# Binary 3x3 convolution block: the opening runs four images' first convolutions on both sets of banks by turns

### Which function is being tuned?

```python
P = w1.shape[0]                                   # 128
x_act, x_idle = (x[:, :P], x[:, P:])
residual = x_act
out = bn(bconv3x3(x_act, w1, stride=1), ...)      # signs of x and of w, 3x3, padding 1
out = hardtanh(out + residual)
x_idle = x_idle + move0_bias
out = channel_shuffle(concatenate([out, x_idle]))
x_act2, x_idle2 = (out[:, :P], out[:, P:])
residual = x_act2
out = bn(bconv3x3(x_act2, w2, stride=1), ...)
out = hardtanh(out + residual)
x_idle2 = x_idle2 + move1_bias
out = channel_shuffle(concatenate([out, x_idle2]))
```

### Which lines change?

The opening is written out. Seven convolutions in a fixed order, `OPENING`, take the two sets of banks by turns: the first convolutions of images 0 to 3, the second ones of images 0 and 1, then the first of image 4. Each waits for the sum of the convolution two places before it, which had the same banks; `buffers` now also gives whose semaphores that sum raises. The steady order begins at image 4. The 8-matmul runs on zeros between convolutions are gone, and the run ahead of the first convolution has 32 instead of 24. ScalarE adds the constant to the passed channels one or two at a time in other places, from turn 0 on, and GpSimd's stores follow that order. VectorE takes the signs of the second weights after packing image 1.

```diff
@@ -39,8 +39,7 @@
 AHEAD_AT_START = 5
 PASS_AT_START = 4
 PASS_TURN = 6
-WARM_UP = 24
-WARM_GAP = 8
+WARM_UP = 32
 FILL = 12
@@ -50,12 +49,12 @@
 PARAMS = 12
-def steps(fori, unroll, head, turns, count=IMAGES + 3):
-    for c in range(head):
+def steps(fori, unroll, head, turns, count=IMAGES + 3, skip=0):
+    for c in range(skip, head):
         yield 0, c
     with fori(0, turns) as it:
         for c in range(head, head + unroll):
@@ -91,15 +90,21 @@
     return n + 1 + half + (n - (IMAGES - 2) if in_halves(n) else 0)
+OPENING = ((0, 0), (0, 1), (0, 2), (0, 3), (1, 0), (1, 1), (0, 4))
 def buffers(k, n):
+    if isinstance(n, int) and (k, n) in OPENING:
+        at = OPENING.index((k, n))
+        return at % 2, *((OPENING[at - 2][0], OPENING[at - 2][1] + 1) if at >= 2 else (0, 0))
     if k == 1 and isinstance(n, int) and n == IMAGES - 2:
-        return 0, IMAGES
+        return 0, 0, IMAGES
     if k == 1 and is_last(n):
-        return 1, IMAGES - 2
-    return k, n
+        return 1, 1, IMAGES - 2
+    return k, k, n
 def high_slot(it, c):
@@ -111,7 +116,7 @@
 PASS_HEAD_LOADS = {c: (c + PASS_AT_START - 1,) for c in (1, 2, 3, 4)}
 PASS_LOADS = {5: (8,), 6: (9,), 7: (10,), 9: (11,), 10: (12,), 11: (13,)}
 PASS_LAST_LOADS = {5: (8, 9), 6: (10, 11), 7: (12, 13)}
-PASS_HEAD_ADDS = {1: (0, 1), 2: (2, 3), 3: (4, 5)}
+PASS_HEAD_ADDS = {0: (0,), 1: (1,), 2: (2, 3), 3: (4, 5)}
 PASS_ADDS = {4: (6,), 5: (7,), 7: (8,), 8: (9,), 9: (10,), 11: (11,)}
 PASS_LAST_ADDS = {4: (6,), 5: (7,), 7: (8, 9), 8: (10, 11), 9: (12, 13)}
@@ -397,21 +402,56 @@
             nc.vector.tensor_tensor(high_add, bias[:, 0:1], par[:, MOVE1:MOVE1 + 1], ALU.add).then_inc(s_params, 1)
             dve.wait_ge(s_params, 1)
+            scale_lower(1)
+            pack(0, 1, reused=False)
             take_signs(1)
-            for it, c in steps(dve.Fori, MAIN_SLOTS, head=4, turns=3):
+            def take_second(it, c, reused=True):
+                n = image(it, c)
+                slot, turn = main_slot(it, c)
+                dve.wait_ge(mix_in[slot], turn * 16 + 16)
+                dve.wait_ge(clipped[0], n + 1)
+                take_upper(1, main[slot], thresh, n, reused)
+                take_lower(1, main[slot], thresh, n, reused)
+                pack(1, n)
+            def clip_first(it, c):
+                n = image(it, c)
+                clip(0, main[main_slot(it, c)[0]][:, :], (low_summed, n), (up_summed, n))
+            sum_low(0, main[0], 0)
+            sum_up(0, main[0], 0)
+            scale_lower(2)
+            pack(0, 2)
+            clip_first(0, 0)
+            sum_low(0, main[1], 1)
+            sum_up(0, main[1], 1)
+            clip_first(0, 1)
+            scale_lower(3)
+            pack(0, 3)
+            sum_low(0, main[2], 2)
+            sum_up(0, main[2], 2)
+            take_second(0, 0, reused=False)
+            clip_first(0, 2)
+            sum_low(0, main[3], 3)
+            sum_up(0, main[3], 3)
+            take_second(0, 1)
+            scale_lower(4)
+            pack(0, 4)
+            sum_low(1, main[0], 0)
+            sum_up(1, main[0], 0)
+            for it, c in steps(dve.Fori, MAIN_SLOTS, head=4, turns=3, skip=4):
                 now, leaving, before, last, ahead = (image(it, c + d) for d in (0, -1, -2, -3, 1))
                 if leaving is not None:
-                    clip(0, main[main_slot(it, c - 1)[0]][:, :], (low_summed, leaving), (up_summed, leaving))
+                    clip_first(it, c - 1)
                 if before is not None:
-                    slot, turn = main_slot(it, c - 2)
-                    dve.wait_ge(mix_in[slot], turn * 16 + 16)
-                    dve.wait_ge(clipped[0], before + 1)
-                    take_upper(1, main[slot], thresh, before, reused=last is not None)
-                    take_lower(1, main[slot], thresh, before, reused=last is not None)
-                    pack(1, before, reused=last is not None)
+                    take_second(it, c - 2)
                 if last is not None:
                     tile = main[main_slot(it, c - 3)[0]]
                     if in_halves(last):
@@ -481,35 +521,47 @@
             pe.wait_ge(s_chain, 1)
             keep_busy(WARM_UP)
             pe.wait_ge(s_signs[0], 1)
-            for it, c in steps(pe.Fori, 1, head=3, turns=IMAGES - 3):
+            for n in range(4):
+                pe.wait_ge(packed_ready[0], n + 1)
+                if n >= 2:
+                    pe.wait_ge(up_summed[0], n - 1)
+                taps(0, n, 0, 2)
+                if n >= 1:
+                    take_off(0, n - 1)
+                taps(0, n, 2, TAPS - 2).then_inc(conv_ready[0], 1)
+            pe.wait_ge(s_signs[1], 1)
+            for n in range(2):
+                pe.wait_ge(packed_ready[1], n + 1)
+                pe.wait_ge(up_summed[0], n + 3)
+                taps(1, n, 0, 4)
+                if n == 0:
+                    take_off(0, 3)
+                else:
+                    take_off(1, 0)
+                taps(1, n, 4, TAPS - 4).then_inc(conv_ready[1], 1)
+            for it, c in steps(pe.Fori, 1, head=5, turns=IMAGES - 5, skip=4):
                 now, before, last = (image(it, c - d, 1) for d in (0, 2, 3))
                 if now is not None:
+                    by, users = buffers(0, now)[1:]
                     pe.wait_ge(packed_ready[0], now + 1)
-                    if not isinstance(now, int) or now > 0:
-                        pe.wait_ge(up_summed[0], now)
+                    pe.wait_ge(up_summed[by], users)
                     taps(0, now, 0, 5)
                 if last is not None and (now is not None or before is None):
                     take_off(1, last)
                 if now is not None:
                     taps(0, now, 5, TAPS - 5).then_inc(conv_ready[0], 1)
-                if before is None and now is not None:
-                    keep_busy(WARM_GAP)
-                if isinstance(before, int) and before == 0:
-                    pe.wait_ge(s_signs[1], 1)
                 if before is not None:
-                    b, users = buffers(1, before)
-                    if last is not None:
-                        pe.wait_ge(up_summed[b], users)
+                    b, by, users = buffers(1, before)
+                    pe.wait_ge(up_summed[by], users)
                     if now is None and not is_last(before):
                         keep_busy(FILL, b)
                     pe.wait_ge(packed_ready[1], before + 1)
                     taps(1, before, 0, 4)
                 if now is not None:
                     take_off(0, now)
-                if before is None and now is not None:
-                    keep_busy(WARM_GAP)
                 if now is None and before is not None:
                     take_off(1, last)
                 if before is not None:
@@ -522,11 +574,11 @@
             def round_low(k, n, reused):
                 act_engine.wait_ge(conv_ready[k], n + 1)
-                b, users = buffers(k, n)
+                b, by, users = buffers(k, n)
                 if reused:
-                    act_engine.wait_ge(low_summed[b], users)
-                    act_engine.wait_ge(up_ready[b], users)
+                    act_engine.wait_ge(low_summed[by], users)
+                    act_engine.wait_ge(up_ready[by], users)
                 nc.scalar.activation(chunk_view(low_conv[b][:, :]), bank_view(b), ACT.Copy, bias=0.0,
                                      scale=GRID / RADIX).then_inc(low_ready[k], 1)
@@ -552,30 +604,58 @@
             act_engine.wait_ge(s_first, 16)
             nc.scalar.activation(rows(upper[0], 1, HROWS + 1), rows(main[0], 0, HROWS + 1), ACT.Sign,
                                  bias=tiny, scale=LARGE).then_inc(upper_ready[0], 1)
-            for it, c in steps(act_engine.Fori, MAIN_SLOTS, head=4, turns=3):
-                now, leaving, before, last = (image(it, c - d) for d in (0, 1, 2, 3))
-                if image(it, c + 1) is not None:
-                    take_signs(it, c + 1)
-                if isinstance(now, int) and now == 0:
-                    act_engine.wait_ge(s_params, 1)
-                if leaving is not None:
-                    slot, turn = high_slot(it, c - 1)
-                    if not isinstance(leaving, int) or leaving >= HIGH_SLOTS:
-                        act_engine.wait_ge(high_out[slot], turn * 16)
-                    act_engine.wait_ge(clipped[0], leaving + 1)
-                    nc.scalar.activation(high_tile[slot][:, :], main[main_slot(it, c - 1)[0]][:, :], ACT.Identity,
-                                         bias=high_add).then_inc(moved, 1)
-                if is_last(leaving):
-                    round_low(1, last, reused=True)
-                if now is not None:
-                    round_low(0, now, reused=not isinstance(now, int) or now > 0)
+            def move(it, c):
+                n = image(it, c)
+                slot, turn = high_slot(it, c)
+                if not isinstance(n, int) or n >= HIGH_SLOTS:
```

(67 more changed lines are left out.)

### Where does the old version spend its time?

One profiled execution on the slowest core, in us unless ns is written; L12 is line 12 of the kernel. 1 busy time (PEld: TensorE's weight loads), 2 busy tenths in 40 slices (PEclk: granted clock), 3 DMA queues, 4 the chain that ended last, 5 costly groups with the idle time before them and its releaser, 6 DMA issues. The chain is left out here.

```text
span 506.5 us, 6963 instructions
## 1 busy us (share of the span) xinstructions
PE 461.4 (91%) x2628; PEld 255.2 (50%) x2628; DVE 453.3 (89%) x361; ACT 417.7 (82%) x227; POOL 136.4 (27%) x131
## 2 busy tenths in 40 slices
PE   5999989999999899999999999999999999999670
PEld 2455545555555455555555555555555555555330
DVE  4677998999999999999999999999999999999574
ACT  2676896979999888978998788978998789878963
POOL 0011222223332232233332232333332232334210
PEclk9899999999999999999999999999999999999986
DMA  7999997899999999999999999999999999999997
GB/s 305 427 364 428 426 422 325 325 428 415 423 407 429 425 422 423 395 428 416 431 413 423 426 423 420 404 427 422 432 415 424 426 422 425 412 382 393 429 426 325
DMA packets 24426, 206.83 MB, mean 408 GB/s; under 512 B 3296, under 2 KB 3296, under 8 KB 12512
## 3 DMA queue, kind: packets, MB, share of 16 engines
q1 hardware_dynamic: 12352, 103.95, 50.7%
q0 software_dynamic: 7168, 51.38, 24.2%
q10 hardware_dynamic: 4896, 51.38, 23.9%
HBM read 103.95 MB, written 102.76 MB: 408 GB/s over the span
## 5 line engine op out<-in xcount | busy, mean ns | idle before, releaser
L458 PE MATMUL conv<-packed,signs 128*128 128x392 f16 x2304 | 414.3, 335 | 27.3 <-DVE main L334 17.1
L458 PEld LDWEIGHTS conv<-packed,signs 128*128 128x128 f16 x2304 | 223.3, 98 | 207.7 <-issue 44.1
L627 POOL TENSOR_SCALAR main<-main,t 128x1568 f32<-128x1568 f32 x58 | 95.3, 1643 | 225.4 <-DVE packed L319 218.9
L530 ACT ACTIVATE low_conv<-conv 128x1568 f16<-128x1568 f32 x64 | 94.0, 1468 | 62.0 <-PE conv L458 62.0
L334 DVE SCALAR_TENSOR_TENSOR main<-conv,t,main 128x1568 f32<-128x1568 f32 x64 | 118.3, 1848 | 17.2 <-PE conv L468 17.2
L326 DVE SCALAR_TENSOR_TENSOR main<-low_conv,t,main 128x1568 f32<-128x1568 f16 x64 | 120.8, 1889 | 3.3 <-ACT low_conv L530 3.3
L568 ACT ACTIVATE high<-main,t 128x3136 f32<-128x3136 f32 x32 | 92.7, 2897 | 5.3 <-DVE main L341 5.3
L587 ACT ACTIVATE main<-main,t 128x3136 f32<-128x3136 f32 x30 | 87.0, 2900 | 2.2 <-DVE main L341 1.5
L319 DVE TENSOR_TENSOR packed<-upper,lower 128x1680 f16<-128x1680 f16 x64 | 66.2, 1034 | 11.3 <-PE conv L458 4.2
L341 DVE TENSOR_SCALAR main<-main,t 128x3136 f32<-128x3136 f32 (+1 forms) x37 | 67.5, 1824 | 1.4
L540 ACT ACTIVATE upper<-main,t 128x1624 f16<-128x1624 f32 x31 | 50.9, 1641 | 5.4 <-DMA main<-x 5.4
(11 more groups left out here) (43 smaller groups left out, 20.5 us busy)
## 6 DMA issues: line engine op xcount, KB each, us to landing
main<-x SPq DMA_DIRECT2D x31, 1568.0 KB, 15.1
out<-main ACTq DMA_DIRECT2D x30, 1568.0 KB, 11.6
pass<-x SPq DMA_DIRECT2D x32, 784.0 KB, 12.1
main<-x SPq DMA_DIRECT2D x32, 784.0 KB, 8.4
out<-high POOLq DMA_DIRECT2D x32, 784.0 KB, 8.6
out<-pass POOLq DMA_DIRECT2D x32, 784.0 KB, 12.5
out<-main ACTq DMA_DIRECT2D x4, 784.0 KB, 6.7
main<-w SPq DMA_DIRECT2D x2, 576.0 KB, 8.5
```

Source lines behind the costliest of these rows:

```text
L458: ins = nc.tensor.matmul(conv[b][:, chunk * BANK:chunk * BANK + CHUNK], signs[k][:, tap * P:(tap + 1) * P], window[:, :, 0:SIDE], start=(t ...
L530: nc.scalar.activation(chunk_view(low_conv[b][:, :]), bank_view(b), ACT.Copy, bias=0.0, scale=GRID / RADIX).then_inc(low_ready[k], 1)
L627: return nc.gpsimd.tensor_scalar(part, part, high[:, 1:2], low[:, 1:2], ALU.min, ALU.max)
```

### What were the times without the change?

| what | value |
|---|---|
| median of 3 runs | 507.87 us (507.7 to 508.65) |
| time of the profiled execution | 508.29 us |
| its span in the profile | 506.5 us |
| TensorE (PE) busy | 461.4 us, 91% |
| VectorE (DVE) busy | 453.3 us, 89% |
| ScalarE (ACT) busy | 417.7 us, 82% |
| moved by DMA | 206.83 MB, mean 408 GB/s |
| PE waits for L334 (sum_up) over the run | 17.1 us |

### What was predicted before the run?

TensorE was taken to set the opening's pace and transfers the end: 4.6 us plus up to 3.5, less about 1.5, put TensorE about 6.5 us ahead, of which 5 us would reach the end: 502.9 us, range 500.5 to 507.0.

### What happened to the run time?

New time over old: 1.0038, so close to no change.

The changed kernel took 510.26 us (median of 22 runs, 507.49 to 515.58) against 508.04 us for the kernel before (22 runs, 506.99 to 509.47). The ratio is 1.0038, 95% interval 1.0023 to 1.0053: slower by 0.4%, where 502.9 us and faster had been forecast. All ratios leave out the few executions that were more than 1.5% above the fastest of their kernel, here one of the changed kernel's 22 (515.58 us). The profiled execution took 510.87 us with a span of 509.1 us.

The account below looks back on a forecast made before the run.

Parts of the forecast that it names:

- Six convolutions end 4.6 us sooner: TensorE's opening: with both sets of banks by turns, six convolutions end near 59.3 us instead of about 63.9.
- Eight more warm-up matmuls: Ahead of the first convolution: it should not begin at the lower clock, 6.31 against 7.65 us, about 1.2 us saved.
- The wait before image 1's second convolution: TensorE's opening: a wait of about 1.4 us stays before the second image's second convolution.
- The wait of 1.9 us before the fourth first convolution: TensorE's opening: it stays because ScalarE moves image 0 (2.9 us) ahead of the signs of image 3.
- The low clock that it might bring: After the new 1.9 us wait, TensorE may run at a low clock, about 1.5 us.
- Up to 3.5 us more at 72.75 us: TensorE: the 1.93 us wait and the slow 16 matmuls (4.54 against about 2.91 us) should go.
- The transfers' part: Transfers decide how much of TensorE's lead reaches the end; 5 us expected, the rest becoming transfer waits near the end.
- A hole of 6.0 us in the transfers: Two slices after 76 us at 325 instead of 425 GB/s: upper bound on an earlier opening's gain, most expected to close.
- The range and the chances: Whole kernel: 500.5 to 507.0 us; faster 0.80, within 0.2% 0.09, slower 0.11.
- new waits that lower the clock in the opening: Slower case: ScalarE and VectorE waits lower TensorE's clock, pushing the steady part back; about 509.5 us, slower 0.11.

### Why was the prediction wrong?

- **The main cause, a term that the prediction did not have.** ScalarE's first store, that of image 0, was issued 2.6 us earlier than before, while the other queues still had a backlog, and as the first transfer on ScalarE's queue its issue lasted 4.96 us instead of 0.40. ScalarE could not take the next image's signs or do its next rounding meanwhile; TensorE then waited 2.45 us and ran on at the lower clock (40 matmuls in 8.12 instead of 6.98 us). Its lead of 2.9 us became a lag of 2.0 us. With one 6 KB load on ScalarE's queue beforehand, and nothing else changed, the issue took 0.37 us and the kernel's ratio to the one before fell from 1.0038 (interval 1.0023 to 1.0053) to 0.9958 (0.9917 to 0.9998) with the load at the start and to 0.9932 (0.9901 to 0.9962) with the load at 55 us. By these medians the hold is worth 0.8 to 1.06%, 4 to 5.4 us, and turns a gain of 0.4 to 0.7% into a loss of 0.4%. One activation more instead of the load left the hold (4.78 us) and the loss (1.004) as they were. The prediction took every ScalarE instruction at its mean time and counted no issue of a transfer at all.
- **"Six convolutions end 4.6 us sooner" failed.** They ended 0.8 us later, at 64.7 us. The first load landed later (the first convolution began at 13.36, not 12.7). Eight more warm-up matmuls did not keep the clock in this execution: they ended at about 10.25 us, the wait after them was 3.10 us, and the first taps were slow again (1.2 us had been counted as saved). In three of the four experiments that had the same 32 warm-up matmuls the wait was 1.34 to 1.98 us and the first 44 taps took 7.67 us instead of 9.21; in the fourth it was 2.02 us and they took 9.30. So this saving comes in some executions and not in others. The wait before image 1's second convolution was 3.11 us, not 1.4, since the mixed channels, asked for at 40.01 us, were there only at 51.6, and VectorE waited 1.25 us for them; and the 16 taps after it took 5.41 us, not 2.9. The prediction had worked out that wait from the engines alone, as if the transfer were there. With the loads of images 5 to 7 issued behind these channels VectorE did not wait for them, and its signs were packed 1.6 us after TensorE's last taps had ended, near the 1.4 of the prediction.
- **The wait of 1.9 us before the fourth first convolution was right**: 2.03 us. The low clock that it might bring did not come in this execution.
- **"Up to 3.5 us more at 72.75 us" was right**: the wait and the slow taps there were gone, and the lead went from -0.8 to 2.9 us (64.7 against 63.9 us for the end of the sixth convolution, then 74.88 against 77.79 for the next run of 40 matmuls). But 1.6 of these 3.5 us, the slow 16 taps, are not in every execution of the kernel before: in two variants of it with a 6 KB load added, the same wait (1.94 us) was followed by 16 taps in 2.91 us.
- **The transfers' part was right in kind.** A hole of 6.0 us in the transfers was given as the bound. The hole was not closed in the changed kernel (338 and 300 GB/s in the two slices, 325 and 325 before), because loads wait for image 0's store and that store was held: with the 6 KB load at the start the two slices had 386 and 394 GB/s. When the late landing of the mixed channels was taken away too, with zero matmuls in TensorE's wait there and 46 of them at the start, the hole closed (share 1.00 from 80 to 90 us). TensorE was then 7.0 us ahead at the run of 40 after the first store, and the median time fell by 4.7 us; in the profiled execution of that kernel VectorE's later waits for transfers were 9.3 us instead of 5.4.
- **The range and the chances** left 0.11 for slower and gave as its reason new waits that lower the clock in the opening. That happened too, but with zero matmuls in the longest of these waits the kernel was still no faster than before (1.0005).

What stays open: why only a large first store is held. A first load of 6 KB at 42 or 55 us, with the transfer engines as full (shares 1.02 and 0.94), was issued in 0.38 us. Size, direction and the loop around the store were not told apart. That the hold ends when the other queues run dry is read from three executions (share 0.20, 0.20 and 0.29 in the microsecond in which it ended or in the one before), not tested by itself. What the low clocks of the opening cost is not settled either: the kernel with the load at 55 us alone and the one with the early load and more zero matmuls have the same ratio, 0.9932.

### What carries over to other kernels?

When a change moves work earlier, list the instructions that had met an idle resource only by their place, transfer issues above all, and ask what they meet now. Look for the longest single duration of an issue line, not its mean: 33 stores of 0.34 us and one of 4.96 look cheap in a median. If an engine that computes also issues large stores, let it send something small on its queue before the first of them. And order transfers by when their data is needed, not by which is ready to be asked for: here that took away VectorE's wait of 2.31 us for one image's mixed channels, though its gain in time (0.25%) lies within the intervals.

### What did the runs show of the hardware?

- The first large store on ScalarE's queue, issued under backlog, held the engine for 4.96, 4.52 and 4.78 us in three kernels without an earlier transfer on that queue, and for 0.37 us in all six that had one (four variants of the changed kernel, two of the kernel before, whose store came at 80.23 and 80.28 us while the other queues were at work).
- Under that backlog the packets of a store that was issued at once still came late: issued at 77.49 us, ScalarE's queue moved one packet before 81 us.
- GpSimd's store issues, 0.62 us as a rule, took 1.98 and 1.87 us where they began beside VectorE's clip of a whole image:

```profile
27.90 1.91 DVE L346 TENSOR_SCALAR main<-main,t 128x3136 f32<-128x3136 f32 x1
27.95 1.98 POOL L716 DMA_DIRECT2D out<-pass  x1 [25.75 <-ACT pass L620]
```

The Trainium skill, page "SBUF — State Buffer", section "SBUF: two separate sides", says that a VectorE instruction in a two-port mode takes the port pair that it shares with GpSimd for its whole length and that GpSimd cannot write its descriptors meanwhile. This trace fits it: the issue ended 0.12 us after the clip (29.93 against 29.81).

- A wait of about 2 us does not always lower TensorE's clock. The wait of 2.03 us before the fourth first convolution left it at full clock in the changed kernel (1.00 from 30 to 40 us) and not in the run with one activation more (0.83), where the eight taps after it took 2.43 us instead of 1.54:

```profile
35.39 2.43 PE L498 MATMUL conv<-packed,signs 128*128 128x392 f16 x8 [2.03 <-DVE packed L324]
```

This is one way in which executions of one kernel can differ; all but one of the changed kernel's spread from 507.49 to 514.03 us.
